# Layer 2 cross attention: each step of the context's norm goes directly behind the same step of x's norm

## The chip, the cores and the metric

One NeuronCore of a Trainium2 chip runs the whole program. The metric is the device time of one execution in microseconds (us), given as the median of several runs. TensorE does the matrix products and transposes, VectorE and ScalarE read and write the on-chip buffers, GpSimd fills constants, and SyncE starts the transfers. Each engine works through its own list of instructions in order, and semaphores tie the lists together.

## What is computed

A decoder of four layers, each with self attention, cross attention and a mixture of experts, on x of 2 x 512 tokens x 128 channels in float32. The context has 2 x 77 tokens x 96 channels. The change is in the cross attention of layer 2:

```python
xn  = layer_norm(x,  norm_g,  norm_b)      # x:  (2, 512, 128)
xfn = layer_norm(xf, tnorm_g, tnorm_b)     # xf: (2, 77, 96), the context
q = xn @ Wq + bq;  k = xfn @ Wk + bk;  v = xfn @ Wv + bv      # 16 heads of 8
w = softmax(q k^T / sqrt(8));  y = w @ v
```

x is also normalised once more ahead of this block by the caller (`_layernorm`, without gain), and both norms of x are done as one (`twice=True`). The cross attention of layer 1 is of the same shape, but normalises x alone, and takes the context as it is.

## The kernel before

Everything is kept with channels on the partitions: `c.x` is 128 x 1024 (two batches of 512 columns, called halves here), the context is 96 x 154. A norm therefore works across partitions, and TensorE does its sums. `LayerNorm` (lines 215 to 326) does it in steps, each step for two halves in turn:

1. centre: TensorE multiplies the half by I - 1/D into bank 0 or 1 (line 267).
2. squares: ScalarE squares the bank into `ln_squares` (line 290); VectorE then copies the bank to `ln_centered` (line 304).
3. means: TensorE sums the squares, one column for each 128 tokens (line 274, `consts,ln_squares` in the rows).
4. root: ScalarE takes the square root (line 295), VectorE the reciprocal (line 311); both work on `ln_rstd`.
5. spread: TensorE turns and repeats the reciprocals over the partitions, into the bank of step 1 (line 280, `consts,ln_rstd`).
6. scale: VectorE multiplies (line 320) and, where there is a gain, applies gain and bias with one `tensor_scalar` (line 324), and counts `ln_out_ready`.

All norms share the banks and the three scratch tensors. So `wait_source` (line 249) makes TensorE and VectorE wait, ahead of half i of a norm, until half i of the norm before it is out. A float32 matmul appears in the rows as two passes, each with its own weight load.

`NarrowCross` (from line 1586) is the cross attention of layers 1 and 2. In layer 2 its engines' lists begin so (`tensor` from line 1684, `scalar` 1778, `vector` 1836):

- the whole norm of the context, both batches (77 columns each) in turn, all six steps;
- then the norm of x. Between its steps 1 and 3 stands `project_context` on TensorE (K into bank 4, V into bank 5), and between its steps 2 and 4 stands `take_context` on VectorE (four `tensor_scalar` that put K into `self.k`, line 1823, and two additions that put V into `self.v`, line 1831);
- then the projection of the queries, a matmul for each half as soon as that half of the norm is out, into banks 6 and 7, and VectorE's `tensor_scalar` for each (line 1844). TensorE waits for both of these (`q_taken`) and for K, and starts the scores: 16 matmuls a batch with 308 columns, each followed by VectorE's maximum (line 1855), and then the rest of the attention.

ScalarE copies K once more with `k_spare` (line 1785) and then runs the exponentials (line 1801). GpSimd's list (`pool`, lines 1807 to 1816) starts when x of the block before is complete: a memset of V, four small ones, and one of `peaks`, 128 x 4096, which has to be done before the first maximum.

The order is written out by hand for each engine. The block before, the self attention of layer 2, ends with VectorE's addition to x (line 675), and TensorE's list waits there until both halves of x are complete, so that neither norm of the cross attention can start sooner. The block after is the mixture of experts of layer 2.

Of the kernel before, what the change touches and what calls it, by code (L numbers as in the profile page):

```python
# [214 lines left out]
class LayerNorm:  # L215
# [44 lines left out]

    def tensor(self, pe, u, beside=None):
        c, k, r, w = self.c, u["chunk"], u["rows"], self.width(u)
# [7 lines left out]
        for i in range(2):  # L270
            pe.wait_ge(self.squares_ready, 2 * u["n"] + i + 1)
            for g in range(self.tiles(u)):
                at = i * k + g * w
                last = c.mm(c.bank[2 + i][0:w, g:g + 1], self.squares[0:r, at:at + w], mean)
            last.then_inc(self.var_ready, 1)
        for i in range(2):
            pe.wait_ge(self.rstd_ready, 2 * u["n"] + i + 1)
            pe.wait_ge(self.centered_taken, 2 * u["n"] + i + 1)
            for g in range(self.tiles(u)):
                last = c.mm(c.bank[i][0:r, g * w:g * w + w],  # L280
                            self.rstd[0:w, i, g:g + 1].broadcast_to([w, r]), c.const("ident")[0:w, 0:w])
            last.then_inc(self.rstd_spread, 1)

    def scalar(self, act, u):
        c, k, r = self.c, u["chunk"], u["rows"]

        c.nc.scalar.activation(self.table_primer[:], c.const("eps"), ACT.Sqrt)
        for i in range(2):
            act.wait_ge(self.centered_ready, 2 * u["n"] + i + 1)
            c.nc.scalar.activation(self.squares[0:r, i * k:(i + 1) * k], c.bank[i][0:r, 0:k],  # L290
                                   ACT.Square).then_inc(self.squares_ready, 1)
        for i in range(2):
# [6 lines left out]
    def vector(self, dve, u, beside=None):  # L299
        c, k, r = self.c, u["chunk"], u["rows"]  # L300
# [7 lines left out]
        for i in range(2):  # L308
# [6 lines left out]
            last.then_inc(self.rstd_ready, 1)  # L315
        for i in range(2):
            cut = slice(i * k, (i + 1) * k)
# [8 lines left out]
            last.then_inc(self.out_ready, 1)  # L326


# [1257 lines left out]
class NarrowCross:  # L1586
# [19 lines left out]
    def __init__(self, c, ln, index, s):  # L1606
# [3 lines left out]
        if late:  # L1610
            self.context = c.part(15000, B * L)
            self.ctx_norm = ln.use(c.ctx_t, self.context, (c.ctx_loaded, 16), whole=True, rows=CD, chunk=L,
                                   gain=c.par(s, "tg", CD), bias=c.par(s, "tb", CD))
        self.norm = ln.use(c.x, c.h, (c.x_ready, 2 * index + 2), gain=c.par(s, "g") if late else None,
# [69 lines left out]
    def tensor(self, pe):  # L1684
# [1816 lines left out]
```

## Time and profile before

| | |
|---|---|
| median of 3 runs | 1392.85 us (1392.52 to 1395.68) |
| profiled execution | 1396.64 us, its span 1394.8 us |
| TensorE busy | 93% of the span |
| VectorE / ScalarE / GpSimd busy | 51% / 37% / 18% |
| granted TensorE clock, mean | 0.936 |

The span goes from the first to the last instruction, and all times of rows are microseconds from its start. A timeline row is: start, duration, engine, line, operation, what it writes and reads, its shape, how many were merged, and in brackets how long the engine had been idle and what ended that. A merged row's duration runs from the first start to the last end. A windows row is: the stretch and its length, then for TensorE's matmuls, its weight loads, VectorE, ScalarE and GpSimd the busy time and the instructions, then the granted clock, the share of the transfers and GB/s. The last pass of a matmul has its pipeline's drain in its duration. Where a helper issues the matmul, its line is 212. Granted clock 1.00 is 2.4 GHz, 0.50 is 1.2 GHz.

### The profile page before, as it was taken

To read this page: it belongs to the slowest core of one execution; us is meant where nothing else is said; L and a number is where in the kernel's file an instruction comes from. 1 tells how busy PE (TensorE), PEld (TensorE's weight loads), DVE (VectorE), ACT (ScalarE), POOL (GpSimd) and SP (SyncE) were. 2 spreads that over 40 slices of the span, in tenths; PEclk is the share of its full clock that TensorE was granted. 3 is DMA by queue.
4 is the path that set the end of the run, shared out by engine and by line. 5 is a ranking of instruction groups with operands and counts; after the bars stand their busy time and mean duration, and the time that the engine had idled before them with its cause. 6 is when DMAs were issued, how large, how long until landed. Compare 5 with 4: busy or idle time off the path is not lost.

```text
span 1394.8 us, 18923 instructions
## 1 busy us (share of the span) xinstructions
PE 1298.4 (93%) x6944; PEld 722.1 (52%) x6944; DVE 712.9 (51%) x1945; ACT 520.0 (37%) x1217; POOL 256.3 (18%) x336
## 2 busy tenths in 40 slices
PE   7999999968999999999999888999999887889999
PEld 4664444447745444556456544444655475545443
DVE  4744333334556433677577454533677387435433
ACT  2355122224335222156066225333355454024233
POOL 0115000150102100000000102599533242000000
PEclk9999999969979999999999889999799868979999
DMA  7000100100000100100000000010300001000110
GB/s 278 1 1 1 64 27 23 47 3 2 2 0 1 33 32 16 46 1 2 1 1 2 0 1 1 31 31 15 121 1 1 1 2 53 0 0 1 40 36 16
DMA packets 8267, 32.66 MB, mean 23 GB/s; under 512 B 1296, under 2 KB 2416, under 8 KB 7536
## 3 DMA queue, kind: packets, MB, share of 16 engines
q1 hardware_dynamic: 8176, 31.46, 6.3%
q8 instruction: 56, 0.92, 0.3%
q14 instruction: 35, 0.29, 0.1%
HBM read 30.67 MB, written 0.52 MB: 22 GB/s over the span
## 4 chain that ended last, share of the span: by engine, by line
PE 87%; DVE 7%; ACT 2%; POOL 1%; issue 1%; DMA 0%; POOLq 0%; SPq 0%; DVEq 0%; ACTq 0%
PE bank L212 81%; PE bank L548 3%; DVE arena L1157 1%; PE bank L1710 1%; PE bank L575 1%; PE bank L731 0%; DMA early_params<-in_params_l0a 0%; PE bank L1020 0%; DVE arena L3135 0%; DVE arena L1855 0%; PE bank L2046 0%; DVE arena L324 0%; ACT hidden L2164 0%; PE bank L1742 0%; DVE arena L374 0%
## 5 line engine op out<-in xcount | busy, mean ns | idle before, releaser
L2623 DVE TENSOR_TENSOR arena<-arena,bank 128x512 f32<-128x512 f32 (+1 forms) x240 | 160.6, 686 | 286.5 <-PE bank L212 168.0
L212 PE MATMUL bank<-arena 32*128 32x96 f32 (+12 forms) x2036 | 259.7, 412 | 32.3 <-ACT arena L3100 10.1
L212 PE MATMUL bank<-h,expert_weights 128*128 128x512 f32 (+1 forms) x536 | 261.9, 593 | 0.0
L212 PE MATMUL bank<-arena,expert_weights 128*128 128x512 f32 (+1 forms) x480 | 237.8, 593 | 0.0
L212 PEld LDWEIGHTS bank<-arena 32*128 32x128 f32 (+7 forms) x2036 | 154.9, 192 | 99.3 <-issue 29.5
L212 PEld LDWEIGHTS bank<-h,expert_weights 128*128 128x128 f32 (+1 forms) x536 | 99.9, 188 | 123.8 <-issue 119.4
L212 PEld LDWEIGHTS bank<-arena,expert_weights 128*128 128x128 f32 (+1 forms) x480 | 91.0, 190 | 109.3 <-issue 95.2
L2512 ACT ACTIVATE arena<-bank 128x512 f32<-128x512 f32 (+1 forms) x112 | 66.9, 597 | 198.1 <-PE bank L212 198.1
L212 PE MATMUL bank<-scaled_h,expert_weights 128*128 128x512 f32 x168 | 85.8, 592 | 0.0
L2512 ACT ACTIVATE arena<-bank,params_l3f 128x512 f32<-128x512 f32 x64 | 43.4, 687 | 69.0 <-PE bank L212 68.9
L2512 ACT ACTIVATE arena<-bank,params_l2f 128x512 f32<-128x512 f32 x64 | 43.5, 687 | 66.1 <-PE bank L212 66.0
L2248 DVE CUSTOM_DVE_ANT_0 arena<-bank,arena 128x128 f32<-128x128 f32 (+3 forms) x128 | 56.3, 488 | 19.8 <-PE bank L212 19.5
L605 ACT ACTIVATE probs<-probs,peaks 128x128 f32<-128x128 f32 (+2 forms) x64 | 35.2, 551 | 80.4 <-DVE peaks L644 80.4
L622 POOL COPY arena<-l2a_recips 128x512 f32<-128x512 f32 x16 | 9.9, 616 | 300.2 <-DVE l2a_recips L653 300.2
L290 ACT ACTIVATE ln_squares<-bank 128x512 f32<-128x512 f32 (+1 forms) x30 | 17.0, 572 | 115.5 <-PE bank L212 115.5
L212 PE MATMUL bank<-arena,early_params 128*128 128x128 f32 (+3 forms) x186 | 51.0, 434 | 4.6 <-DVE arena L662 3.1
L2529 POOL TENSOR_TENSOR arena<-arena 128x512 f32<-128x512 f32 (+1 forms) x28 | 36.1, 1296 | 99.2 <-ACT arena L2518 99.2
L212 PEld LDWEIGHTS bank<-scaled_h,expert_weights 128*128 128x128 f32 x168 | 31.2, 186 | 40.9 <-issue 39.9
L212 PE MATMUL bank<-h,early_params 128*128 128x512 f32 x96 | 45.7, 627 | 0.8 <-DVE x L675 0.8
L212 PE MATMUL bank<-consts,ln_rstd 128*128 128x128 f32 (+1 forms) x228 | 42.4, 361 | 2.4 <-DVE ln_rstd L311 1.4
L212 PE MATMUL bank<-x,consts 128*128 128x512 f32 x48 | 31.4, 771 | 14.1 <-DMA early_params<-in_params_l0a 7.2
L212 PEld LDWEIGHTS bank<-arena,early_params 128*128 128x128 f32 (+1 forms) x186 | 32.9, 211 | 19.6 <-issue 11.2
(345 smaller groups left out, 1848.3 us busy)
## 6 DMA issues: line engine op xcount, KB each, us to landing
expert_weights<-in_l0f_experts SPq DMA_DIRECT2D x8, 768.0 KB, 4.5
expert_weights<-in_l1f_experts SPq DMA_DIRECT2D x8, 544.0 KB, 4.0
expert_weights<-in_l2f_experts SPq DMA_DIRECT2D x8, 512.0 KB, 3.5
early_params<-in_dft SPq DMA_DIRECT2D x2, 2048.0 KB, 10.1
expert_weights<-in_l3f_experts SPq DMA_DIRECT2D x8, 512.0 KB, 3.5
early_params<-in_params_l2a SPq DMA_DIRECT2D x1, 2061.5 KB, 11.4
params_l3x<-in_params_l3x SPq DMA_DIRECT2D x1, 1288.5 KB, 14.1
early_params<-in_params_l0x SPq DMA_DIRECT2D x1, 1024.5 KB, 7.9
```

Of the source, the lines that this page charges most:

```text
L212: return self.nc.tensor.matmul(out, lhsT, rhs, start=start, stop=stop, skip_group_check=True)
L290: c.nc.scalar.activation(self.squares[0:r, i * k:(i + 1) * k], c.bank[i][0:r, 0:k], ACT.Square).then_inc(self.squares_ready, 1)
L548: last = c.nc.tensor.transpose(c.bank[3 + side][:, i * P:(i + 1) * P], self.probs(2 * k + side)[:, i * P:(i + 1) * P], c.const("ident"))
L575: last = c.nc.tensor.transpose(c.bank[7][:, qt * P:(qt + 1) * P], self.expanded[:, qt * P:(qt + 1) * P], c.const("ident"))
L605: last = c.nc.scalar.activation(values, values, ACT.Exp, bias=c.peaks[:, peak:peak + 1], scale=-1.0, accum_out=c.totals[:, total:total + 1])
L622: self.c.nc.gpsimd.tensor_copy(self.expanded.rearrange("p (h r) -> p h r", r=P // self.sums), self.recips[:, first:first + TT * self.sums] ...
L1157: v.tensor_reduce(self.peaks[:, n % 2, at:at + 3 * (P + 1) + 1:P + 1], self.ring(key)[:, 0:4 * K].rearrange("p (u k) -> p u k", u=4), AX.X ...
L1710: last = c.nc.tensor.transpose(self.ring(("turn", n))[:, t * P:(t + 1) * P], self.peaks[:, b, t, j * P:(j + 1) * P], c.const("ident"))
L2248: last = v.tensor_tensor_reduce(self.scratch[:, self.places[key] % 4, at:at + width], self.ring(key)[:, at:at + width], self.mask[:, S - w ...
L2512: c.nc.scalar.activation(self.slot(k), c.bank[2 + k % self.banks][0:w, :], func, bias=bias, scale=1.0).then_inc(self.bent_ready, 1)
L2529: self.c.nc.gpsimd.tensor_tensor(self.slot(k), self.slot(k), self.linear[0:w, k % 3, :], ALU.mult).then_inc(self.product_ready, 1)
L2623: v.tensor_tensor(self.slot(k), self.slot(k), other, ALU.mult).then_inc(self.hidden_ready, 1)
```

## The change

A new class `ContextNorm` holds the six steps of the context's norm as methods, and each is called directly behind the same step of x's norm, on the same engine. It has its own scratch in the arena, its own banks (4 and 5), its own reciprocals (in `peaks`) and semaphores that other blocks use too, so it shares nothing with x's norm. Centre, squares, copy, root, reciprocal and scale now work on both batches of the context at once (154 columns); means and spread stay two matmuls. `project_context` and `take_context` move from the middle of x's norm to behind all of it, and wait for the context's scale. Other blocks keep their code.

```diff
@@ LayerNorm.tensor
+        if with_means:
+            with_means(pe)
         for i in range(2):
             pe.wait_ge(self.rstd_ready, 2 * u["n"] + i + 1)
...
+        if with_spread:
+            with_spread(pe)
@@ LayerNorm.scalar: with_squares(act) behind both squares, with_roots(act) behind both roots
@@ LayerNorm.vector: with_scales(dve) behind both reciprocals
+class ContextNorm:
+    def center(self, pe):
+        c.mm(c.bank[4][0:CD, 0:B * L], c.const("center96", CD), c.ctx_t[0:CD, :]).then_inc(...)
+    def square(self, act):      # waits for center; Square of bank 4, 96 x 154
+    def take(self, dve):        # waits for square; tensor_copy of bank 4
+    def means(self, pe):
+        pe.wait_ge(*self.step["squares"].at(1))
+        for b in range(B):
+            last = c.mm(c.bank[5][0:L, b:b + 1], self.squares[0:CD, b * L:(b + 1) * L], ...)
+    def root(self, act):        # waits for means; Sqrt, 77 x 2
+    def invert(self, dve):      # waits for root; reciprocal, 77 x 2
+    def spread(self, pe):       # waits for invert and take; two matmuls into bank 4
+    def scale(self, dve):
+        dve.wait_ge(*self.step["spread"].at(1))
+        c.dve_then(dve, v.tensor_tensor(self.out, self.centered, c.bank[4], ALU.mult))
+        v.tensor_scalar(self.out, self.out, tg, tb, ALU.mult, ALU.add).then_inc(...)
@@ NarrowCross.project_context
-            pe.wait_ge(*self.ln.done(self.ctx_norm))
+            pe.wait_ge(*self.ctx_norm.step["out"].at(1))
@@ NarrowCross.tensor
-            self.ln.tensor(pe, self.ctx_norm)
-        self.ln.tensor(pe, self.norm, self.project_context)
+            self.ln.tensor(pe, self.norm, self.ctx_norm.center, self.ctx_norm.means, self.ctx_norm.spread)
+            self.project_context(pe)
@@ NarrowCross.scalar
-            self.ln.scalar(act, self.ctx_norm)
-        self.ln.scalar(act, self.norm)
+            self.ln.scalar(act, self.norm, self.ctx_norm.square, self.ctx_norm.root)
@@ NarrowCross.vector
-            self.ln.vector(dve, self.ctx_norm)
-        self.ln.vector(dve, self.norm, self.take_context)
+            self.ln.vector(dve, self.norm, self.ctx_norm.take, self.ctx_norm.invert)
+            self.ctx_norm.scale(dve)
+            self.take_context(dve)
```

## Rows read from the trace of the kernel before

**Rows 1.** The page: shares of the chain that ended last, by engine.

```profile
PE 87%; DVE 7%; ACT 2%; POOL 1%; issue 1%; DMA 0%; POOLq 0%; SPq 0%; DVEq 0%; ACTq 0%
```

**Rows 2.** Chain of waits in order of time, layer 2 (start, us, what).

```profile
785.49 2.90 DVE arena L324
...
788.53 14.45 PE bank L212 x46
...
803.80 0.89 PE bank L212 x6
```

**Rows 3.** Timeline, layer 2, all engines, until the first matmul of x's norm.

```profile
783.24 0.56 PE L212 MATMUL bank<-context,consts 96*96 96x77 f32 x4 [0.84 <-DVE x L675]
...
784.79 0.56 PE L212 MATMUL bank<-consts,ln_rstd 77*96 77x77 f32 x4 [0.37 <-DVE ln_rstd L311]
784.82 3.51 POOL L1816 MEMSET arena<- 128x4096 f32 x1
785.23 0.23 DVE L320 TENSOR_TENSOR arena<-ln_centered,bank 96x77 f32<-96x77 f32 x1 [0.32 <-PE bank L212]
785.49 2.89 DVE L324 TENSOR_SCALAR arena<-arena,early_params 96x77 f32<-96x77 f32 x1
...
788.44 0.32 DVE L324 TENSOR_SCALAR arena<-arena,early_params 96x77 f32<-96x77 f32 x1
...
788.53 3.75 PE L212 MATMUL bank<-x,consts 128*128 128x512 f32 x4 [3.17 <-DVE arena L324]
```

**Rows 4.** Windows of layer 2 (busy by engine, PEclk is the granted clock).

```profile
783.20:788.50 5.30, 1.59 (x12) 1.21 (x13) 3.90 (x8) 0.92 (x5) 5.02 (x6) 0.93 0.00 0
788.50:793.20 4.70, 4.67 (x9) 2.63 (x10) 1.11 (x3) 1.19 (x2) 0.00 (x0) 0.50 0.02 3
...
796.70:803.80 7.10, 6.26 (x21) 4.23 (x21) 4.15 (x7) 2.79 (x6) 0.00 (x0) 0.67 0.00 0
```

**Rows 5.** Timeline of TensorE, then of VectorE: the last norm of layer 3's cross attention.

```profile
1257.43 2.13 PE L212 MATMUL bank<-arena,consts 128*128 128x512 f32 x4
...
1261.16 2.04 PE L212 MATMUL bank<-consts,ln_rstd 128*128 128x128 f32 x16
...
1262.35 0.69 DVE L320 TENSOR_TENSOR arena<-ln_centered,bank 128x512 f32<-128x512 f32 x1 [0.54 <-PE bank L212]
```

**Rows 6.** Timeline, layer 2, rest of the prologue.

```profile
792.07 0.72 PE L212 MATMUL bank<-arena,early_params 96*128 96x154 f32 x2
...
793.65 1.47 DVE L1823 TENSOR_SCALAR arena<-bank,early_params,consts 128x154 f32<-128x154 f32 x4
795.04 0.48 DVE L1831 TENSOR_TENSOR arena<-bank,early_params 77x128 f32<-77x128 f32 x2
...
796.71 3.76 PE L212 MATMUL bank<-consts,ln_rstd 128*128 128x128 f32 x16
...
800.27 2.69 PE L212 MATMUL bank<-h,early_params 128*128 128x512 f32 x4
...
801.24 0.55 DVE L324 TENSOR_SCALAR h<-h,early_params 128x512 f32<-128x512 f32 x1
...
803.00 0.75 DVE L1844 TENSOR_SCALAR arena<-bank,early_params 128x512 f32<-128x512 f32 x1 [0.32 <-PE bank L212]
```

**Rows 7.** Timeline of layer 1's cross attention: GpSimd's memset, VectorE's reciprocal.

```profile
368.80 3.51 POOL L1816 MEMSET arena<- 128x4096 f32 x1
...
371.48 0.16 DVE L311 RECIPROCAL ln_rstd<-ln_rstd 128x4 f32<-128x4 f32 x1
```

**Rows 8.** Windows of layer 1's prologue.

```profile
371.90:374.70 2.80, 2.80 (x13) 2.80 (x14) 0.88 (x3) 1.95 (x4) 0.41 (x1) 0.50 0.00 0
375.30:378.00 2.70, 1.92 (x6) 0.34 (x5) 2.07 (x3) 0.00 (x0) 0.00 (x0) 1.00 0.00 0
```

**Rows 9.** Windows of the attention behind the prologue: layer 1, then layer 2.

```profile
378.00:408.00 30.00, 27.08 (x120) 14.06 (x120) 16.97 (x36) 6.14 (x12) 0.00 (x0) 0.66 0.00 1
803.80:833.80 30.00, 27.15 (x134) 13.69 (x135) 17.41 (x37) 6.86 (x14) 0.00 (x0) 0.77 0.00 1
```

More of the change, by code:

```diff
@@ L315, in vector @@
             last.then_inc(self.rstd_ready, 1)
+        if with_scales:
+            with_scales(dve)
         for i in range(2):
@@ L326, in vector, with __init__ @@
             last.then_inc(self.out_ready, 1)
+class ContextNorm:
+    def __init__(self, c, s, out, scratch):
+        self.c, self.s, self.out = c, s, out
+        self.centered, self.squares = scratch
+        self.rstd = c.peaks[0:L, 0:B]
+        kept = dict(centered="q_projected", squares="probs_ready", taken="q_taken", means="shifted_scores_ready",
+                    roots="out_taken", scales="v_ready", spread="weighted", out="recips_expanded")
+        self.step = {name: c.since("narrow_" + other) for name, other in kept.items()}
+        for other in kept.values():
+            c.counted("narrow_" + other, 1)
+    def center(self, pe):
+        c = self.c
+        c.mm(c.bank[4][0:CD, 0:B * L], c.const("center96", CD), c.ctx_t[0:CD, :]).then_inc(self.step["centered"].semaphore, 1)
+    def square(self, act):
+        c = self.c
+        act.wait_ge(*self.step["centered"].at(1))
+        c.nc.scalar.activation(self.squares[0:CD, :], c.bank[4][0:CD, 0:B * L],
+                               ACT.Square).then_inc(self.step["squares"].semaphore, 1)
+    def take(self, dve):
+        c = self.c
+        dve.wait_ge(*self.step["squares"].at(1))
+        c.nc.vector.tensor_copy(self.centered[0:CD, :], c.bank[4][0:CD, 0:B * L]).then_inc(self.step["taken"].semaphore, 1)
+    def means(self, pe):
+        c = self.c
+        pe.wait_ge(*self.step["squares"].at(1))
+        for b in range(B):
+            last = c.mm(c.bank[5][0:L, b:b + 1], self.squares[0:CD, b * L:(b + 1) * L], c.const("mean96", CD)[:, 0:1])
+        last.then_inc(self.step["means"].semaphore, 1)
+    def root(self, act):
+        c = self.c
+        act.wait_ge(*self.step["means"].at(1))
+        c.nc.scalar.activation(self.rstd, c.bank[5][0:L, 0:B], ACT.Sqrt, bias=c.const("eps", L),
+                               scale=1.0).then_inc(self.step["roots"].semaphore, 1)
+    def invert(self, dve):
+        dve.wait_ge(*self.step["roots"].at(1))
+        self.c.nc.vector.reciprocal(self.rstd, self.rstd).then_inc(self.step["scales"].semaphore, 1)
+    def spread(self, pe):
+        c = self.c
+        pe.wait_ge(*self.step["scales"].at(1))
+        pe.wait_ge(*self.step["taken"].at(1))
+        for b in range(B):
+            last = c.mm(c.bank[4][0:CD, b * L:(b + 1) * L], self.rstd[:, b:b + 1].broadcast_to([L, CD]),
+                        c.const("ident")[0:L, 0:L])
+        last.then_inc(self.step["spread"].semaphore, 1)
+    def scale(self, dve):
+        c, v = self.c, self.c.nc.vector
+        dve.wait_ge(*self.step["spread"].at(1))
+        c.dve_then(dve, v.tensor_tensor(self.out[0:CD, :], self.centered[0:CD, :], c.bank[4][0:CD, 0:B * L], ALU.mult))
+        v.tensor_scalar(self.out[0:CD, :], self.out[0:CD, :], c.par(self.s, "tg", CD), c.par(self.s, "tb", CD), ALU.mult,
+                        ALU.add).then_inc(self.step["out"].semaphore, 1)
@@ L1611, in __init__ @@
             self.context = c.part(15000, B * L)
-            self.ctx_norm = ln.use(c.ctx_t, self.context, (c.ctx_loaded, 16), whole=True, rows=CD, chunk=L,
-                                   gain=c.par(s, "tg", CD), bias=c.par(s, "tb", CD))
+            self.ctx_norm = ContextNorm(c, s, self.context, (c.part(15200, B * L), c.part(15400, B * L)))
         self.norm = ln.use(c.x, c.h, (c.x_ready, 2 * index + 2), gain=c.par(s, "g") if late else None,
@@ L1688, in tensor @@
         if self.ctx_norm:
-            self.ln.tensor(pe, self.ctx_norm)
-        self.ln.tensor(pe, self.norm, self.project_context)
+            self.ln.tensor(pe, self.norm, self.ctx_norm.center, self.ctx_norm.means, self.ctx_norm.spread)
+            self.project_context(pe)
+        else:
+            self.ln.tensor(pe, self.norm, self.project_context)
         semaphore, value = self.ln.done(self.norm)
@@ L1780, in scalar @@
         if self.ctx_norm:
-            self.ln.scalar(act, self.ctx_norm)
-        self.ln.scalar(act, self.norm)
+            self.ln.scalar(act, self.norm, self.ctx_norm.square, self.ctx_norm.root)
+        else:
+            self.ln.scalar(act, self.norm)
         act.wait_ge(*self.k_ready.at(4))
```

12 lines of the change are left out of this document (9 added, 3 removed).

## The prediction

> **What bounds the kernel now.** I read the page first: TensorE holds 87% of the chain that ended last [rows 1], so a stage is worth what it delays TensorE. Then the chain of waits in order of time around the end of layer 2's self attention. There it leaves TensorE: one VectorE instruction, the `tensor_scalar` of the context's norm on 96 x 77 values, stands in it with 2.90 us, and behind it come 14.45 us of TensorE without a break, and the scores start at 803.80 [rows 2]. Then the timeline. The context's norm starts at 783.24, as soon as x of the block before is complete; its scale of the first batch starts at 785.23, and its second `tensor_scalar`, alone, takes 0.32 where the first took 2.89 [rows 3]. What makes the difference is GpSimd: its memset of `peaks` runs from 784.82 for 3.51 us, to 788.33, and the slow `tensor_scalar` ends at 785.49 + 2.89 = 788.38 [rows 3]. So VectorE was held until the memset was done. x's norm waits until the context's norm has left the shared banks, and its first matmul starts at 788.53 after 3.17 us of idle TensorE [rows 3]. The windows show the second price: while TensorE stood nearly idle (1.59 us busy of 5.3) its granted clock fell, and from 788.5 to 793.2 it was 0.50, that is 1.2 GHz; over 796.7 to 803.8 it was 0.67 [rows 4]. The prologue, from the start at 783.24 to the first score at 803.80, is 20.56 us. Nothing else holds it: layer 3's norm with the clock high shows how short x's norm can be [rows 5].
>
> **The change, part by part.** Everything is costed on the time axis of the profiled execution (1396.64 us, span 1394.8); the difference is then taken from the median of 1392.85, which lies 3.79 lower.
>
> *x's norm starts first.* Its wait on the context's norm is gone, since nothing is shared any more. Both wait for x of the block before, so the start moves from 788.53 to 783.3: 5.2 us removed.
>
> *From there to the first scale, clock high.* Layer 3's norm has the same steps and shapes: centre at 1257.43, first scale at 1262.35, so 4.92 us [rows 5]. The context's steps are now in the lists of the same engines. On TensorE its centre and its means stand ahead of x's spread, and its old rows of each step last 0.56 with the drain of the pipeline [rows 3]; the drain is not paid by what follows, and the second pair of passes of 154 columns is merged with the first. I take 0.5 for both together, with ends 0.1 (they fit into waits for ScalarE) and 1.1 (both rows in full). ScalarE's square and root and VectorE's copy and reciprocal come behind both halves' own and lie beside TensorE's means and spread; their cost on the path is nothing, and if VectorE's copy came late it would delay x's reciprocal by 0.3, about what one 96 x 77 operation takes [rows 3]. First scale: 783.3 + 4.92 + 0.5 = 788.7.
>
> *The scales of x.* For each half 0.69 [rows 5] and 0.55 [rows 6], with two handoffs of 0.03: 2.6 for both, to 791.3. The memset has the same start, since it waits for x alone, and ends at 788.33, before the first of these `tensor_scalar`. What VectorE does under the memset now reads a bank or is a reciprocal: under layer 1's memset (368.80 to 372.31) a reciprocal took its usual 0.16 [rows 7], and layer 2's multiply out of a bank took 0.23 [rows 3]. So the stall doesn't come back. The lower bound is that a reciprocal is held up to 788.33: 1.3 us more.
>
> That rests on rows; the Trainium skill's page "GPSIMD Engine Reference" (§ Key points) says that GpSimd shares its SBUF interfaces with VectorE, and that instructions "in a 2-port perf mode or with two SBUF inputs" contend. The stalled `tensor_scalar` is of that kind and the trace agrees, with 2.89 against 0.32. By the rule too nothing in the new order contends before 788.33, so the sum would be the same by it.
>
> *The context's scale*, now behind both scales of x on VectorE: one multiply and one `tensor_scalar` on 154 columns. The old ones of 77 columns took 0.23 and 0.32 [rows 3]; I take 0.6 with the handoffs: 791.9. Its spread on TensorE (0.56 [rows 3]) is done by then, under the scales of x.
>
> *The projections, no longer hidden.* Before, K and V were projected and taken between steps of x's norm. Now TensorE starts K at 791.9. The two passes take 0.72 at the low clock [rows 6], so about 0.4 at the high one; 792.35. VectorE then takes K with 1.47 and V with 0.48 [rows 6]: 794.3. Behind `project_context` in TensorE's list stand the queries, which before could start as soon as the first half of the norm was out. They start at about 792.8 and are done at 794.7 (two halves of four passes; at least 0.86 each by the 2.13 for four such passes [rows 5]). VectorE takes them with 0.75 each [rows 6], 794.3 to 795.9, and is the last. The first score starts at 795.9 + 0.04. The saving with the clock high all the way is 803.80 - 795.9 = 7.9 us.
>
> Who waits behind the new waits: on TensorE, the queries and the scores, counted above. On VectorE, `take_context` and the queries' takes, counted. On ScalarE, the second copy of K starts when K is taken and is followed by the exponentials, which aren't wanted until 16 scores and the first maxima are done, some 10 us later; free. GpSimd and SyncE have nothing that is moved.
>
> *The clock.* It is the term that no row of this order gives. Layer 1's prologue is the nearest: it has x's norm first, no idle TensorE ahead of it, the means and then a spread, and there the clock was 0.50 from 371.9 to 374.7, over the spread, and 1.00 again for the queries, 375.3 to 378.0 [rows 8]. The spread at the low clock takes 3.76 [rows 6], against 2.04 [rows 5]: 1.7 more, of which 0.9 falls ahead of the first scale and the rest delays the second half's, whose end goes from 791.3 to about 792.6. So I take 1.3 off: the saving is 6.6 us. The ends are 0 and 3.2 (low to the end of the queries: their halves take 1.7 each instead of 0.9, from 2.69 for one at either level [rows 6], and the queries then end last, at 793.2 + 1.6 for K and V + 3.4 + 0.2 = 798.4; with the take 799.1).
>
> The sum: 803.80 - 6.6 = 797.2 for the first score; everything behind it moves with it, as the whole rest is started by it and the chain is TensorE's. In the profiled execution 1396.64 - 6.6 = 1390.0; against the median 1392.85 - 6.6 = 1386.25, given as 1386.3.
>
> **The rivals.**
>
> *B, the clock stays high.* x's centre at 783.3 follows TensorE's busy matmuls of the block before with less than a microsecond of idle [rows 3], and the norm then has few gaps; layer 3's norm kept it, by its 2.04 [rows 5]. Saving 7.9: 1384.9. Against it: layer 1's dip [rows 8], and TensorE is idle again from the end of the spread to K's projection, about 2 us.
>
> *C, the clock stays low from the spread to the scores.* Saving 803.80 - 799.15 = 4.7: 1388.2. For it: those 2 us of idle, the short passes of K and V, and that in the prologue before it stayed at 0.50 through all of the means and most of the spread [rows 4]. The Trainium skill, "TensorE: Matmul & The Clock Gate" (§ Part 1, What's actually happening), says that "the default state is throttled, and activity releases the throttle"; the trace agrees in direction, with 0.93 falling to 0.50 behind the idle stretch [rows 4], and by that rule the emptier end of the new prologue speaks for C.
>
> *D, part of it is given back in the attention.* The scores and what follows run at whatever clock they meet: over the first 30 us of the attention layer 1 had 0.66 and layer 2 had 0.77 [rows 9]; the difference is 3.2 us of full clock. In that stretch layer 1 came through 120 matmul passes and layer 2 through 134, 14 of 134 or some 3 us. If layer 2 now meets layer 1's clock, 2.5 to 3 of the 6.6 go: saving 3.8, 1389.0.
>
> *E, the exposed context path costs more than was removed; slower.* The chain from x's last scale to the first score was 2.0 (801.24 + 0.55 = 801.79 [rows 6], to 803.80 [rows 2]) and becomes 4.6. It is slower once the clock's losses exceed the 6.6: C's loss of 1.9 beside the low clock over all of the first 30 us of the attention. From 0.77 to 0.50 there are 8.1 us of full clock; at D's price, about 3 us for 3.2, that costs 7.5. Then 1392.85 - 4.7 + 7.5 = 1395.7. For it speaks only that parts of that stretch are at 0.50 in both layers already; against it, that neither layer was under 0.66.
>
> That the change doesn't do what it says (the norms still one after the other) would need a wait left over between them; the diff leaves none. Then VectorE still meets the memset: time as before. It is in the chance of no change.
>
> **How the numbers follow.** Forecast 45%, B 18%, C 17%, D 15%, E 4%, no effect 1%. This kernel can't be told from the one before within about 0.3%, 4.2 us: 1388.7 to 1397.0. The forecast, B and C's better half are on the fast side, most of D within, E half slower. That gives 0.79 faster, 0.18 the same, 0.03 slower. The range leaves out E and the tail of D, and at the low side B with a clock better than before in the attention: 1383.7 to 1390.3.
>
> **What would show it.** In the changed trace: x's centre within 0.1 us of the last addition of the self attention; no `tensor_scalar` near 2.9 us while the memset runs; the first scale of x about 5.4 to 6.3 after the centre; the context's `tensor_scalar` behind x's, and TensorE idle for about 2 us ahead of K's projection; VectorE's take of the second half of the queries last before the first score, 12.6 to 14 us after the start. The forecast is wrong if a reciprocal or copy is held by the memset, if first score minus start is over 16 us, or if the prologue is short and the rest of the kernel longer by more than 2 us.

## The result, and the profile after

| | before | changed |
|---|---|---|
| first comparison, median | 1392.85 us (5 runs) | 1380.95 us (5 runs) |
| ratio, 95% interval | | 0.9918 [0.9889, 0.9947] |
| second comparison, median | 1392.91 us (35 runs) | 1386.88 us (12 runs) |
| ratio, 95% interval | | 0.9963 [0.9943, 0.9983] |
| third comparison, median | 1392.32 us (27 runs) | 1386.90 us (10 runs) |
| ratio, 95% interval | | 0.9964 [0.9948, 0.9979] |
| profiled execution, span | 1396.64, 1394.8 | 1387.19, 1385.4 |

The change makes the kernel faster. The first comparison put the gain at 11.9 us, and its median of 1380.95 lies outside the stated range of 1383.7 to 1390.3. The two later ones put the gain at 6.0 and 5.4 us. All 27 runs of the changed kernel together have a median of 1386.38 us and scatter by 3.0 us (standard deviation), from 1380.38 to 1391.52. Runs of the kernel before scatter by 3.3 us. With such scatter the median of five runs is uncertain by 1.7 us (an estimate, one standard error). That alone is a poor account of the first five: three of them (1380.38, 1380.62, 1380.95) lie below 1383.10, the lowest of the 22 later ones.

The page after: the chain is TensorE's as before [rows 1].

```profile
span 1385.4 us, 18885 instructions
...
PE 87%; DVE 7%; ACT 2%; issue 1%; POOL 1%; DMA 0%; POOLq 0%; SPq 0%; DVEq 0%; ACTq 0%
```

The timeline after, from x complete at 780.53 to the first score, all engines:

```profile
780.59 1.98 PE L212 MATMUL bank<-x,consts 128*128 128x512 f32 x4 [0.84 <-DVE x L748]
...
782.16 3.51 POOL L1891 MEMSET arena<- 128x4096 f32 x1
...
784.17 0.16 DVE L319 RECIPROCAL ln_rstd<-ln_rstd 128x4 f32<-128x4 f32 x1
...
784.65 3.34 PE L212 MATMUL bank<-consts,ln_rstd 128*128 128x128 f32 x16
...
786.32 0.69 DVE L330 TENSOR_TENSOR h<-ln_centered,bank 128x512 f32<-128x512 f32 x1 [1.04 <-PE bank L212]
...
788.75 0.55 DVE L334 TENSOR_SCALAR h<-h,early_params 128x512 f32<-128x512 f32 x1
...
789.55 0.36 DVE L398 TENSOR_SCALAR arena<-arena,early_params 96x154 f32<-96x154 f32 x1
...
789.97 0.53 PE L212 MATMUL bank<-arena,early_params 96*128 96x154 f32 x2 [1.37 <-DVE arena L398]
...
790.54 1.47 DVE L1898 TENSOR_SCALAR arena<-bank,early_params,consts 128x154 f32<-128x154 f32 x4 [0.62 <-PE bank L212]
...
790.77 1.88 PE L212 MATMUL bank<-h,early_params 128*128 128x512 f32 x4
...
792.32 1.40 DVE L1922 TENSOR_SCALAR arena<-bank,early_params 128x512 f32<-128x512 f32 x2
...
793.78 0.80 PE L212 MATMUL bank<-arena 32*128 32x308 f32 x6 [1.12 <-DVE arena L1922]
```

x's centre starts at 780.59, 0.06 us after x is complete; before it was 5.34 [rows 3]. The memset of `peaks` runs from 782.16 to 785.67, and nothing of VectorE is long in it: the reciprocal takes 0.16. The first scale comes at 786.32, 5.73 after the centre; before it was 10.27 (788.53 to 798.80). Both halves are out at 789.30. Then comes the part that was hidden before: the context's scale ends at 789.91, TensorE, idle for 1.37, starts K, VectorE takes K in 1.47 and V, then the queries (1.40 for both), and the first score starts at 793.78. The prologue is 13.25 us instead of 20.61: 5.28 from the earlier start, 4.54 from the centre to the first scale, nothing from the scales, and 2.47 lost behind them (4.48 instead of 2.01).

The windows after, which answer to [rows 4], and the first 30 us of the attention, which answer to [rows 9]; the last number but two is the granted clock:

```profile
780.50:785.00 4.50, 4.41 (x29) 3.43 (x30) 1.87 (x6) 2.08 (x6) 4.35 (x6) 1.00 0.02 4
785.00:788.50 3.50, 3.50 (x20) 3.39 (x18) 1.89 (x5) 0.09 (x1) 0.67 (x1) 0.52 0.00 0
788.50:793.80 5.30, 2.80 (x14) 1.40 (x13) 4.53 (x12) 1.74 (x5) 0.00 (x0) 1.00 0.00 0
793.80:823.80 30.00, 27.07 (x111) 14.34 (x111) 15.68 (x34) 6.18 (x12) 0.00 (x0) 0.60 0.00 1
```

The clock stayed at 1.00 through the centre and the means, fell over the spread (0.52 on average from 785 to 788.5) and was back for the queries: layer 1's pattern [rows 8], as forecast. But the attention met 0.60 over its first 30 us, against 0.77 before, and took 53.28 us against 49.74. So in this pair of profiles the attention takes back 3.5 of the 7.4 us. The block, from x complete to x complete, went from 70.35 to 66.53 us. The rest of the 9.4 us between the spans lies where nothing was changed: 2.66 ahead of the block, and 2.9 in layer 3's cross attention, whose first norm met another clock (0.67 over 10 us before, the first row below, 0.96 after, the second). From the first score to the end of the span the two kernels therefore take almost the same, 591.0 us before and 591.6 after: what the attention loses, a later stage wins.

```profile
1105.00:1115.00 10.00, 9.44 (x43) 7.11 (x43) 4.59 (x14) 2.03 (x6) 0.00 (x0) 0.67 0.00 1
```

```profile
1098.40:1108.40 10.00, 8.45 (x46) 5.54 (x45) 6.50 (x17) 2.03 (x6) 0.00 (x0) 0.96 0.00 0
```

### The profile page after: what moved, and what is told of

The parts are those of the page before. It is cut to its first block, busy times and chain, and to the rows that moved or that the text cites. A ratio compares the mean times of both kernels' runs of the same rounds, so it can differ in the third digit from the quotient of the medians.

```text
span 1385.4 us, 18885 instructions
## 1 busy us (share of the span) xinstructions
PE 1289.4 (93%) x6922; PEld 716.2 (52%) x6942; DVE 709.9 (51%) x1941; ACT 519.3 (37%) x1214; POOL 256.0 (18%) x336
## 4 chain that ended last, share of the span: by engine, by line
PE 87%; DVE 7%; ACT 2%; issue 1%; POOL 1%; DMA 0%; POOLq 0%; SPq 0%; DVEq 0%; ACTq 0%
PE bank L212 80%; PE bank L621 3%; DVE arena L1230 1%; PE bank L1784 1%; PE bank L648 1%; PE bank L804 0%; DMA early_params<-in_params_l0a 0%; PE bank L1093 0%; DVE arena L3213 0%; DVE arena L1933 0%; PE bank L2124 0%; ACT hidden L2242 0%; PE bank L1816 0%; DVE arena L447 0%; ACT arena L1176 0%
## 5 line engine op out<-in xcount | busy, mean ns | idle before, releaser
L212 PE MATMUL bank<-arena 32*128 32x96 f32 (+12 forms) x2036 | 263.0, 418 | 32.4 <-ACT arena L3178 10.0
L294 ACT ACTIVATE ln_squares<-bank 128x512 f32<-128x512 f32 x28 | 16.6, 596 | 108.0 <-PE bank L212 108.0
L678 ACT ACTIVATE hidden<-hidden,peaks 128x128 f32<-128x128 f32 (+2 forms) x64 | 35.3, 552 | 19.8 <-DVE peaks L717 19.8
L212 PE MATMUL bank<-consts,ln_rstd 128*128 128x128 f32 x224 | 39.1, 346 | 2.2 <-DVE ln_rstd L319 1.3
```

What stands on the lines that cost most here:

```text
L212: return self.nc.tensor.matmul(out, lhsT, rhs, start=start, stop=stop, skip_group_check=True)
L678: last = c.nc.scalar.activation(values, values, ACT.Exp, bias=c.peaks[:, peak:peak + 1], scale=-1.0, accum_out=c.totals[:, total:total + 1])
```

## Experiments

Every kernel has one profile and, against the kernel before, the median of its runs. "Prologue" is from the end of VectorE's last addition to x (line 675) to TensorE's first score, "attention" from there to the end of the last addition of this block, "score to end" from the first score to the end of the span. The instructions behind the first score are the same in all kernels.

| | prologue | attention | block | score to end | ratio, 95% interval |
|---|---|---|---|---|---|
| before | 20.61 | 49.74 | 70.35 | 591.0 | |
| before, again | 20.62 | 48.17 | 68.79 | 594.2 | 1.0008 [0.9988, 1.0028] |
| changed | 13.25 | 53.28 | 66.53 | 591.6 | 0.9918 [0.9889, 0.9947] |
| changed, again | 13.22 | 53.29 | 66.51 | 591.6 | 0.9963 [0.9943, 0.9983] |
| changed, third | 13.18 | 53.28 | 66.46 | 591.7 | 0.9964 [0.9948, 0.9979] |
| before, memset later | 15.07 | 47.81 | 62.88 | 593.2 | 0.9980 [0.9962, 0.9998] |
| before, TensorE kept busy | 17.25 | 48.17 | 65.42 | 587.6 | 0.9989 [0.9965, 1.0013] |
| changed, context's norm behind x's | 15.04 | 47.80 | 62.84 | 593.2 | 0.9957 [0.9933, 0.9981] |
| changed, queries first | 11.25 | 47.78 | 59.03 | 593.4 | 0.9959 [0.9934, 0.9984] |
| changed, TensorE kept busy | 12.22 | 54.27 | 66.49 | 595.9 | 0.9966 [0.9946, 0.9987] |
| changed, one matmul ahead | 13.08 | 49.11 | 62.19 | 595.2 | 0.9962 [0.9944, 0.9979] |
| changed, two matmuls ahead | 14.90 | 51.78 | 66.68 | 593.3 | 1.0004 [0.9984, 1.0024] |
| context's norm, K, V ahead of x | 9.32 | 47.81 | 57.13 | 593.5 | 0.9919 [0.9890, 0.9949] |
| the same, again | 9.32 | 52.18 | 61.50 | 590.4 | 0.9935 [0.9913, 0.9957] |

The attention differs by up to 6.5 us between profiles, and what it loses mostly comes back behind it: "score to end" less the attention is 545.4 to 546.1 us in six of the seven profiles whose attention took 47.8 to 49.1, and 538.3 to 541.6 in the seven whose attention took longer. The exception, with TensorE kept busy in the kernel before, has 539.4. So a short attention alone is no gain of the kernel.

### Both kernels again

No edit. They ask how much of the 11.9 us is the change's.

> The kernel before, unchanged, timed against itself. The change was forecast at 6.6 us and measured at 11.9 between medians. Theory 1 (scatter): the change's own part is the 6 to 7 us of the prologue, and the rest is that other stages meet another clock from run to run (in the two profiles the stages outside this block already differ by 2.7 us at the start and 2.9 us in layer 3). Then this kernel's runs scatter over 5 us or more, the ratio to itself may come out up to 0.3% off 1, and its profile shows stages that differ by 2 to 3 us from the first profile although nothing was changed. Theory 2 (systematic): the change saves 10 to 12 us in every run; then this kernel repeats within 1 to 2 us in the median and in each stage. The prologue from x complete to the first score: 20.6 us by both.

> The changed kernel again. Theory 1: 5 to 9 us less than before, with single runs up to 7 us apart; the prologue near 13.2 us, the attention behind it anywhere between the 49.7 us of before and the 53.3 us of the first changed profile. Theory 2: 11 to 12 us less again, and the attention behind the prologue about as in the first changed profile.

> The changed kernel a third time, to narrow its effect. The first time it was 11.9 us between medians (5 runs), the second 6.0 (12 runs). By scatter: 4 to 9 us faster than before here; the profile repeats the prologue of 13.2 and the attention of 53.3. If the first number was the true one: 10 us or more.

The kernel before came to 1394.30 (12 runs, 1388.34 to 1398.05), the ratio to itself is 1. Its prologue repeats to 0.01 us. Its stages around do not: ahead of the block the second profile was 1.83 us shorter, the attention 1.57 shorter, the experts behind 3.23 longer (132.37 against 129.14) and layer 3's self attention 1.6 longer, so that the two spans differ by 1.4 only. The changed kernel came to 1386.88 and 1386.90. The later medians are those of theory 1, scatter. One part of it fell: the changed kernel's own block did not vary. Its prologue, its attention and the experts' stage (128.98) were within 0.1 us in three profiles, and so was all of the time from the first score to the end. What varied between them was the time ahead of the block: x complete at 780.53, 783.14 and 777.94. Over the fourteen profiles x is complete between 776.2 and 783.2 us, and a large part of that arises at the very start: the first addition to x starts between 25.7 and 31.0 us.

### The stall alone

```diff
 def pool(self, pool):
...
+        if self.ctx_norm:
+            pool.wait_ge(*self.ln.done(self.ctx_norm))
         v.memset(self.peaks, 0.0).then_inc(self.filled.semaphore, 1)
```

> The kernel before, with GpSimd's memset of peaks waiting until the context's norm is out, so that nothing stalls its tensor_scalar; the order of the norms is the old one. Theory A (order): the stall was 2.6 us of the 5.2 us by which x's norm started late; x's centre starts 2.6 us after the start instead of 5.3, the clock still falls there (TensorE has only short passes), the prologue is 17 to 18 us and the kernel 2.5 to 3.5 us faster. Theory B (clock through the stall): the shorter idle stretch keeps the clock high, the prologue is about 14.5 to 15.5 us and the kernel 5 to 6 us faster, so that most of the change's gain is the stall's.

```profile
781.84 0.32 DVE L324 TENSOR_SCALAR arena<-arena,early_params 96x77 f32<-96x77 f32 x1
...
782.30 1.96 PE L212 MATMUL bank<-x,consts 128*128 128x512 f32 x4 [0.60 <-DVE arena L324]
...
782.71 3.51 POOL L1818 MEMSET arena<- 128x4096 f32 x1 [1.48 <-DVE arena L324]
...
787.63 3.64 PE L212 MATMUL bank<-consts,ln_rstd 128*128 128x128 f32 x16 [0.99 <-DVE ln_rstd L311]
...
794.60 0.80 PE L212 MATMUL bank<-arena 32*128 32x308 f32 x6 [0.84 <-DVE arena L1846]
```

In this timeline of the kernel with the later memset the context's first `tensor_scalar` takes 0.32, x's centre starts at 782.30, 2.77 us after x is complete, and it takes 1.96 where it took 3.75 before [rows 3]: the clock had not fallen. The prologue is 15.07 us, in theory B's range. So of the 7.4 us that the change takes from the prologue, 5.5 can be had by leaving the old order and moving one memset. The kernel is 4.1 us faster in the median (1388.84); expected by B were 5 to 6, and the interval (0.3 to 5.3) reaches up to that.

### The clock alone

```diff
             self.ln.tensor(pe, self.ctx_norm)
+            for _ in range(4):
+                c.mm(c.bank[6][:, :], c.const("center128"), c.x[:, 0:512])
```

> The kernel before, with four more matmuls of 128x512 on TensorE behind the context's norm (their result goes to a bank that is written again and is not used), which fill the 3.2 us in which it stood idle; stall and order stay. If the low clock was a price of the idle stretch: the clock stays 1.00 into x's norm, which starts at 5.5 us as before or up to 0.4 later, and the prologue is 15.5 to 17 us instead of 20.6, the kernel 3.5 to 5 us faster. If the clock falls there for another reason, or costs little: prologue 20.5 to 21 us, no gain.

```profile
783.10 3.51 POOL L1818 MEMSET arena<- 128x4096 f32 x1
...
783.48 5.36 PE L212 MATMUL bank<-x,consts 128*128 128x512 f32 x12
...
783.78 2.89 DVE L324 TENSOR_SCALAR arena<-arena,early_params 96x77 f32<-96x77 f32 x1
...
788.02 0.60 ACT L290 ACTIVATE ln_squares<-bank 128x512 f32<-128x512 f32 x1 [4.92 <-PE bank L212]
...
792.21 3.17 PE L212 MATMUL bank<-consts,ln_rstd 128*128 128x128 f32 x16 [0.99 <-DVE ln_rstd L311]
...
798.72 0.80 PE L212 MATMUL bank<-arena 32*128 32x308 f32 x6 [0.85 <-DVE arena L1846]
```

The stall is there (2.89 us for the `tensor_scalar`, under the memset from 783.10), and behind the four unused matmuls x's centre still follows at the high clock: the twelve passes shown take 5.36 us together, and the first square starts at 788.02, 6.55 after x is complete, where it was 7.42 (790.61) before. The prologue is 17.25 us, 3.4 less than before with the same stall and more work. That is the clock's part in the prologue, shown. The prologue is a little longer than expected (15.5 to 17), as x's spread still met the low clock for a part (3.17 us). Over all runs the gain is 2.6 us in the median and its interval holds zero, so in the whole kernel it is not settled.

### The interleaving, and the order behind it

First the steps of the context's norm all behind x's norm, then the change with the queries ahead of K and V:

```diff
-            self.ln.tensor(pe, self.norm, self.ctx_norm.center, self.ctx_norm.means, self.ctx_norm.spread)
+            self.ln.tensor(pe, self.norm)
+            self.ctx_norm.center(pe)
+            self.ctx_norm.means(pe)
+            self.ctx_norm.spread(pe)
... and so on ScalarE and VectorE
```

> The changed kernel without the interleaving: the whole of x's norm first, then all six steps of the context's norm with the new class, then K and V. Theory A (it is the order that pays, not the interleaving): x's centre starts 0.06 us after x is complete as in the change, VectorE's context scale comes at about 9.7 to 10.3 us instead of 9.0, the prologue is 13.8 to 14.5 us against 13.25, and the kernel is 4.5 to 6.5 us faster than before. Theory B (the interleaving is needed): the exposed chain of nine short steps costs 3 us or more, prologue over 16 us, kernel 2 to 3 us faster than before at most.

```diff
@@ NarrowCross.tensor: project_context(pe) moved from ahead of the two query matmuls to behind them
@@ NarrowCross.vector
             self.ctx_norm.scale(dve)
-            self.take_context(dve)
...
             v.tensor_scalar(self.q[:, b * S:(b + 1) * S], ...)
+        self.take_context(dve)
```

> The changed kernel with the queries' projection and its take ahead of K's and V's on TensorE and VectorE, and V's take the only thing behind. TensorE then works in the 1.4 us in which it stood idle ahead of K. If the exposed K and V path is the price of the new order, as in the prediction: prologue 12.2 to 12.8 us against 13.25, that is 0.5 to 1 us less. If the last link was VectorE's total work: no change in the prologue (13.2), since VectorE has the same instructions.

Timeline of the first, then of the second:

```profile
786.06 0.43 PE L212 MATMUL bank<-context,consts 96*96 96x154 f32 x2
...
789.15 0.36 DVE L398 TENSOR_SCALAR arena<-arena,early_params 96x154 f32<-96x154 f32 x1
...
789.57 0.88 PE L212 MATMUL bank<-arena,early_params 96*128 96x154 f32 x2 [0.80 <-DVE arena L398]
...
791.09 3.62 PE L212 MATMUL bank<-h,early_params 128*128 128x512 f32 x4
...
795.56 0.31 PEld L212 LDWEIGHTS bank<-arena 32*128 32x128 f32 x6 [2.42 <-DVE arena L1929]
```

```profile
780.74 2.03 PE L212 MATMUL bank<-consts,ln_rstd 128*128 128x128 f32 x16
...
783.24 0.30 PEld L212 LDWEIGHTS bank<-h,early_params 128*128 128x128 f32 x2 [0.29 <-DVE h L334]
...
785.38 0.43 PE L212 MATMUL bank<-arena,early_params 96*128 96x154 f32 x2
...
786.25 1.47 DVE L1899 TENSOR_SCALAR arena<-bank,early_params,consts 128x154 f32<-128x154 f32 x4
...
787.87 0.80 PE L212 MATMUL bank<-arena 32*128 32x308 f32 x6 [1.62 <-DVE arena L1899]
```

Without interleaving the context's `tensor_scalar` comes at 789.15, 8.63 us after x is complete, and the interleaved one at 9.02 (789.55 - 780.53); the later place of the chain cost nothing, because x's spread met the high clock here. The prologue was 15.04, longer than expected, since the queries met the low one: 3.62 us for four passes instead of 1.88. Theory A stands in the median: 1387.88, against 1386.88 and 1386.90 for the change. In the medians the alternation of the steps is worth nothing that these runs can tell. The profiles give it a small value in the prologue. Where x's spread met the high clock with the steps alternating, the context's `tensor_scalar` comes 8.0 us after x is complete (784.62 - 776.62, queries first), 0.6 sooner than here.

With the queries first TensorE's idle stretch ahead of K is gone (queries from 783.24, K at 785.38) and V's take is no longer ahead of the scores. The prologue is 11.25, 2.0 less, more than expected, but the spread took 2.03 instead of 3.34. x's last scale ends 7.75 us after x is complete instead of 8.77, so 1.0 of the 2.0 is the clock, and 1.0 is left for the order, the upper end of what was expected. In the median there is no gain over the change (1387.82).

### What decides the attention's clock

```diff
+            c.mm(c.bank[6][:, :], c.const("center128"), c.x[:, 0:512])        # ahead of K's projection
+            c.mm(c.bank[6][:, 0:256], c.const("center128"), c.x[:, 0:256])
...
+            c.mm(c.bank[3][:, :], c.const("center128"), c.x[:, 0:512])        # behind the queries
```

> The changed kernel with two more matmuls (512 and 256 columns) on TensorE in its idle stretch ahead of K's projection and one more of 512 columns between the queries and the scores; their results aren't used. In the change's profile the attention behind took 53.3 us at a mean clock of 0.60 over its first 30 us, against 48.2 to 49.7 us at 0.77 to 0.83 before. Theory A (the emptier end of the new prologue gives the clock away): the clock stays high longer into the scores, the attention takes 48 to 51 us, prologue 13.3 to 13.6, kernel 2 to 4 us faster than the change. Theory B (the attention's own short matmuls, and when the chip looks, decide): the attention stays at 52 to 54 us, or moves in either direction without a gain in the median over several runs.

```diff
+            for _ in range(1):      # range(2) in the other
+                c.mm(c.bank[6][:, :], c.const("center128"), c.x[:, 0:512])
             self.ln.tensor(pe, self.norm, self.ctx_norm.center, self.ctx_norm.means, self.ctx_norm.spread)
```

> The changed kernel with one unused matmul of 128x512 (0.86 us) on TensorE ahead of x's centre, so that the whole prologue and the attention come 0.86 us later against whatever the clock follows. Theory A (when the chip looks decides what the attention costs): prologue 14.1 us give or take 0.8, the attention leaves the 53.3 us of both profiles of the changed kernel and goes towards 48 us, so that the added work costs nothing or even gains up to 3 us in the block. Theory B (the change gives the attention a low clock by the work ahead of it): attention 53 to 54 us again, block 0.9 us longer than 66.5.

> The same with two such matmuls (1.71 us). Theory A: prologue 15 us give or take 0.8, attention again another than 53.3, between 47.8 and 54. Theory B: attention 53 to 54, block 68.2.

Windows of the prologue and of the attention's first 30 us: with TensorE kept busy, then with one matmul ahead, then with two.

```profile
778.70:790.90 12.20, 11.30 (x62) 7.65 (x62) 8.18 (x21) 3.83 (x11) 5.02 (x6) 1.00 0.01 1
790.90:820.90 30.00, 27.60 (x107) 14.84 (x110) 15.42 (x32) 5.10 (x10) 0.00 (x0) 0.54 0.00 1
```

```profile
776.70:789.80 13.10, 9.96 (x58) 7.04 (x58) 8.20 (x21) 3.86 (x11) 5.02 (x6) 1.00 0.00 1
789.80:819.80 30.00, 27.22 (x140) 14.56 (x144) 17.70 (x38) 8.40 (x16) 0.00 (x0) 0.77 0.00 1
```

```profile
782.70:797.60 14.90, 12.09 (x63) 7.67 (x63) 8.25 (x20) 4.81 (x11) 5.02 (x6) 0.88 0.01 1
797.60:827.60 30.00, 27.15 (x120) 13.76 (x120) 16.47 (x36) 6.14 (x12) 0.00 (x0) 0.66 0.00 1
```

With TensorE busy the prologue's clock was 1.00 and the attention's was 0.54, the lowest of all; theory A of that experiment falls. The emptier end of the new prologue is not what costs the attention its clock. Work of 0.86 us ahead changed it: one unused matmul left the prologue at 13.08 (it no longer met the low clock) and brought the attention from 53.3 to 49.1. Two gave 14.90 and 51.78. Theory B of the shifts falls. Theory A, that the moment at which the attention begins decides, fits, but isn't shown: the added matmul changes what TensorE did before as well as the moment. Nor was the shorter attention a gain of the kernel, as the time from the first score to the end grew from 591.6 to 595.2. In the medians the first shift cost nothing (1386.82) and the second 5.8 us for 1.7 us of work (1392.71).

The same runs price the low clock over x's spread. With one matmul ahead the spread took 2.03:

```profile
781.72 2.03 PE L212 MATMUL bank<-consts,ln_rstd 128*128 128x128 f32 x16
```

Less the 0.86 us of added work that prologue is 12.2 us, and 12.22 is also the prologue with TensorE kept busy behind the spread, which ran at the high clock too. The changed kernel's 13.2 is 1.0 more.

### The context's norm, K and V ahead of x

```diff
@@ SelfHeads.tensor, output projection of batch 1 in layer 2's self attention
         for i, weights in enumerate(self.weights):
+            # i = 0: centre; 1: means; 2: spread; 4: project_context
+            if i < len(between) and between[i]:
+                between[i](pe)
             last = c.mm(c.bank[7][:, :], weights, self.rows[:, i, :], ...)
@@ SelfHeads.vector
+        if ahead: ahead(dve)      # take, invert, scale, take_context
         dve.wait_ge(self.projected, ...)
@@ NarrowCross.pool
-        pool.wait_ge(c.x_ready, 2 * self.index + 2)
+        pool.wait_ge(heads.rows_ready, ...)          # the rows of the self attention are out
...
+        pool.wait_ge(*self.ctx_norm.step["out"].at(1))
         v.memset(self.peaks, 0.0)
```

The context's tensors lie in `scaled_h`, which is free there.

> The context's norm, K and V are moved ahead of x altogether: their steps stand on TensorE between the output projection's matmuls of layer 2's self attention, on VectorE ahead of its last addition to x, and GpSimd's memsets start when the attention's rows are out, that of peaks behind the context's scale. The prologue then holds x's norm, the queries and their takes alone: 9.3 us at the high clock, 10.1 with the dip of the spread, against 13.25. The output projection's end moves by the context's matmuls, 1.5 to 2 us later, of which the block pays all unless VectorE's addition was waiting anyway. Kernel 7 to 9 us faster than before if the attention behind takes what it took, 1 to 3 us faster than the change.

> The kernel with the context's norm, K and V ahead of x once more, beside the changed kernel on the same chip. Its prologue was 9.3 us, 3.9 less than the change's, and its attention 47.8; of that 2.0 us come back as the two projections and four short matmuls now in front of x. Expected: 9 to 12 us faster than before, 3 to 6 faster than the changed kernel. If the 11 us were scatter, 6 to 8 us faster than before and within 2 us of the changed kernel.

```profile
765.92 0.69 DVE L737 TENSOR_TENSOR arena<-arena,bank 128x512 f32<-128x512 f32 x1
...
769.91 0.35 DVE L398 TENSOR_SCALAR scaled_h<-scaled_h,early_params 96x154 f32<-96x154 f32 x1
...
770.32 3.51 POOL L1916 MEMSET arena<- 128x4096 f32 x1 [2.02 <-DVE scaled_h L398]
...
771.12 0.43 PE L212 MATMUL bank<-scaled_h,early_params 96*128 96x154 f32 x2
...
771.59 1.48 DVE L1923 TENSOR_SCALAR arena<-bank,early_params,consts 128x154 f32<-128x154 f32 x4 [1.32 <-PE bank L212]
...
775.46 0.75 DVE L752 SCALAR_TENSOR_TENSOR x<-bank,arena,x 128x512 f32<-128x512 f32 x1 [2.01 <-PE bank L212]
...
776.27 1.98 PE L212 MATMUL bank<-x,consts 128*128 128x512 f32 x4 [0.84 <-DVE x L752]
...
784.73 0.75 DVE L1945 TENSOR_SCALAR arena<-bank,early_params 128x512 f32<-128x512 f32 x1 [0.43 <-PE bank L212]
...
785.53 0.80 PE L212 MATMUL bank<-arena 32*128 32x308 f32 x6 [0.84 <-DVE arena L1945]
```

K's projection is at 771.12, between the output projection's matmuls, and VectorE takes K and V while it would wait (still idle for 2.01 us ahead of its addition at 775.46). The prologue holds x's norm and the queries alone: 9.32 us in both profiles, the low end of the expectation, with the clock at 1.00. A part is paid ahead of it: from the end of the attention's last rows (765.92 + 0.69 = 766.61) to x complete (776.21) it takes 9.60 us, against 7.98 in the changed kernel, so that of the 3.9 us of prologue 2.3 are left. The attention was 47.81 in one and 52.18 in the other, from the same program. Medians: 1380.57 (8 runs) and 1384.93 (6 runs), 11.9 and 7.4 us faster than before. Together the fourteen runs lie in two groups, seven from 1379.56 to 1380.75 and seven from 1384.07 to 1386.75, and each median follows the larger group of its few runs. What divides them is not shown. One run of either group was profiled: its time ahead of the block differed by 7.0 us (x complete at 776.21 and 783.24), and from the first score to the end the slower one took 3.0 us less. It is the fastest kernel of the study by its medians. In the comparison that ran both on one chip it leads the changed kernel by 2.0 us (0.9935 against 0.9964). That is below the 3 to 6 us expected and near the 2.3 us that the profiles leave, and the intervals overlap.

## Why the prediction was right or wrong

**What bounds, and what is removed: right.** x's norm started 0.06 us after x was complete; 5.28 us are gone, 5.2 were forecast. The memset stalls nothing in the new order, and no reciprocal or copy was held.

**To the first scale: too dear by 0.6.** Forecast 5.4 and 0.9 for the clock; measured 5.73. The context's centre and means cost about 0.45, close to the 0.5 of the forecast: x's spread starts 4.06 us after x's centre (784.65 - 780.59), and 3.62 with the context's steps behind x's (784.20 - 780.58). It is the clock that was priced too high. From centre to first scale the change took 5.73, and 5.25 with the queries first (781.92 - 776.67), where the spread met the high clock, so the low clock cost 0.48 instead of 0.9. The rest is x's own path: 4.79 with the context's steps behind it (785.37 - 780.58), 4.92 in the forecast.

**The scales and what follows: right.** The exposed path from x's last scale to the first score was forecast at 4.6 us and is 4.48; before it was 2.01.

**The clock in the prologue: right.** The dip over the spread and the return for the queries are layer 1's, and cost 1.0 us of the prologue where 1.3 was forecast. But the dip is not a fixed property of this order: with the queries first, and in the changed kernel with TensorE kept busy, nothing ahead of the spread differs, and the spread ran at the high clock (2.03 us). The forecast for the first score, 14.0 us after x is complete, compares with 13.25, and the saving of 6.6 with 7.4.

**The attention: rival D in the stage, the forecast in the sum.** The attention gave back 3.5 us, rival D's mechanism and somewhat more than its size (2.5 to 3 us); D had a chance of 15%, and all three profiles of the changed kernel show it. The sum took all behind the first score as moved unchanged. In total that came out within 0.6 us of the first profile of before (591.0 and 591.6), but by luck: 3.5 us lost in the attention and 2.9 won in layer 3 cancel, and the second profile of before has 594.2. The same stage takes 47.8 to 54.3 us over fourteen profiles, and 47.8 and 52.2 for one and the same program. So what it took in one profile of before is no property of before, and these runs can't say that the 3.5 us is the change's.

**Where it failed.** The measured 1380.95 lies below the range of 1383.7. The failing step is "How the numbers follow": the range was made of the unknown costs of the change alone, and held the median of before, 1392.85, for exact and the profile's other stages for constant. The first did no harm, as the median of before came to 1392.85, 1392.91 and 1392.32. The three runs shown already spread by 3.2 us. The runs showed in its place that a single run scatters by 3.0 us, that x is complete anywhere from 776.2 to 783.2 us, ahead of all that was changed, and that the same program takes 591.0 or 594.2 us from the first score on. With 3 us of scatter the median of five is uncertain by about 1.7 us (one standard error, an estimate). Wider by that the range would begin at 1382.0, and still miss; by twice that it begins at 1380.3 and holds 1380.95. The centre agrees with the later runs: 22 of them have a median of 1386.90, and all 27 have 1386.38, forecast 1386.3. That it agrees to 0.1 is luck, since the prologue's saving alone was 0.8 off.

Why just the first five runs were low stays open. Chance is a weak answer: if all 27 were draws of one kind, the three lowest would all fall among five given ones about once in 300 times (an estimate from 10 of 2925 ways). The mean granted clock of those three runs was 0.943 to 0.946, that of the 22 later ones 0.936 to 0.943. None of the three was profiled, so no stage can be named.

**What the gain is made of.** The clock and the stall do not add. Moving the memset takes 5.5 us of the prologue, keeping the clock takes 3.4, and the whole change 7.4. The prediction put most on the order; the runs show that the stall, with the low clock that followed from it, was most of the price of the old order in the prologue. In the medians moving the memset gains 4.1 us and the change 5.4 to 6.0.

## What to carry to other kernels

When an instruction is many times longer than its twin, look at what other engines do in just that stretch; here moving one memset on GpSimd was worth about two thirds of a reordering of four engines (4.1 us in the median, with an interval from 0.3 to 5.3). Work that depends on nothing near it (the context's norm, K and V) belongs into an idle stretch further up, rather than interleaved at the point of need. Before believing a difference of some microseconds, profile the unchanged kernel twice and compare stage by stage: a stage bound by TensorE at a changing clock can differ by 4 us for one and the same program. And sum up to the end of the kernel before calling a longer stage a loss: here what one stage lost at a low clock, later ones mostly won back.

## What was not expected of the hardware

The clock granted to TensorE in a stage doesn't follow from what the stage does. The attention of this block, the same instructions in all kernels, met mean clocks between 0.54 and 0.83 over its first 30 us, and 0.86 us more of work ahead of it moved it from 0.60 to 0.77. Nor does it follow from the work just ahead of it, as the two profiles of one program differ. Windows of the first 30 us, for the two profiles of that program, with the context ahead of x:

```profile
785.53:815.53 30.00, 27.23 (x148) 14.49 (x148) 18.43 (x39) 8.77 (x17) 0.00 (x0) 0.83 0.00 1
```

```profile
792.56:822.56 30.00, 27.07 (x116) 13.94 (x120) 16.53 (x36) 6.13 (x12) 0.00 (x0) 0.66 0.00 1
```

On the other hand the pattern repeats in three profiles of the changed kernel (0.60 in each, attention within 0.01 us), though its block began at times up to 5.2 us apart. What it is tied to was not found.
